# Graph attention layer: first-stage splits on VectorE, and a turned one-hot built by comparison

**Profiler page.** How to read it: one execution, slowest core, us unless ns; L and a number is a source line. 1 busy time by engine, 2 the same in 40 slices (tenths; PEclk the granted TensorE clock), 3 DMA queues, 4 the chain that set the end, 5 groups by cost and what they waited for, 6 DMA issues and landing times. The chain is left out here.

```text
span 6406.2 us, 108567 instructions
## 1 busy us (share of the span) xinstructions
PE 4922.5 (77%) x21118; PEld 2608.4 (41%) x21118; DVE 2885.4 (45%) x8280; ACT 1821.9 (28%) x5579; POOL 4663.3 (73%) x5198
## 2 busy tenths in 40 slices
PE   4588888888888885888888888886777777777776
PEld 3444444444444463444444444443333333333333
DVE  5355565655556574333333333333444444444444
ACT  2244444444444452111111111111222222222222
POOL 7477777777777756777777777776777777777775
PEclk8788888888888867888888888888888888888888
DMA  4544444444444454444444444443444444444443
GB/s 111 155 119 120 120 119 120 120 121 120 119 120 119 120 170 142 124 125 124 124 125 125 124 125 124 124 125 104 130 131 130 132 131 130 132 130 131 132 130 107
DMA packets 491384, 806.56 MB, mean 126 GB/s; under 512 B 169641, under 2 KB 339998, under 8 KB 491326
## 3 DMA queue, kind: packets, MB, share of 16 engines
q0 software_dynamic: 225712, 624.70, 34.5%
q1 hardware_dynamic: 221195, 142.27, 8.0%
q10 hardware_dynamic: 44418, 38.94, 1.9%
HBM read 747.76 MB, written 57.71 MB: 126 GB/s over the span
## 5 line engine op out<-in xcount | busy, mean ns | idle before, releaser
L694 POOL DMA_INDIRECT work<-table,idx x4689 | 4442.2, 947 | 1534.9 <-issue 1288.5
L1064 PE MATMUL wide<-work,hots 128*64 128x256 f32 (+1 forms) x9378 | 2900.1, 463 | 777.4 <-DMA work<-table,idx 584.4
L1064 PEld LDWEIGHTS wide<-work,hots 128*64 128x64 f32 x9378 | 1423.4, 163 | 1908.5 <-issue 1366.8
L1647 DVE TENSOR_TENSOR sums<-sums,wide 128x128 f32 x782 | 225.8, 289 | 2053.6 <-PE wide L1080 1912.2
L787 ACT ACTIVATE group_sums<-wide 64x256 f32<-64x256 f32 (+1 forms) x1173 | 444.6, 379 | 1929.7 <-PE wide L1069 1916.5
L1069 PE MATMUL wide<-heads 64*64 64x256 f32 (+1 forms) x2346 | 859.8, 451 | 0.0
L1634 DVE TENSOR_SCALAR hots<-wide,rel_cols,heads 128x64 f32<-128x64 f32 x3126 | 810.7, 334 | 93.9 <-DVE sums L1647 89.5
L1080 PE MATMUL wide<-ident,group_sums 64*128 64x64 f32 x2346 | 384.3, 244 | 126.7 <-ACT group_sums L787 106.3
L1069 PEld LDWEIGHTS wide<-heads 64*64 64x64 f32 x2346 | 243.4, 145 | 573.0 <-issue 573.0
L1469 DVE TENSOR_TENSOR work<-work,wide 128x1024 f32<-128x1024 f32 x391 | 464.7, 1216 | 4.9 <-ACT wide L826 0.7
L1080 PEld LDWEIGHTS wide<-ident,group_sums 64*128 64x128 f32 x2346 | 232.4, 138 | 438.7 <-issue 413.8
(11 more groups left out here) (195 smaller groups left out, 3501.4 us busy)
## 6 DMA issues: line engine op xcount, KB each, us to landing
heads<-table SPq DMA_DIRECT2D x1173, 64.0 KB
work<-table,idx POOLq DMA_INDIRECT x4689
table<-work SPq DMA_DIRECT2D x48, 264.0 KB, 2.7
table<-heads ACTq DMA_DIRECT2D x129, 96.0 KB
heads<-table SPq DMA_DIRECT2D x129, 96.0 KB, 2.5
out<-heads ACTq DMA_DIRECT2D x129, 96.0 KB
work<-in_x SPq DMA_DIRECT2D x48, 256.0 KB, 3.7
work<-in_x SPq DMA_DIRECT2D x20, 512.0 KB, 4.2
```

Of the source, the lines that this page charges most:

```text
L694: pool.indirect_dma_start(gathered(blk.slot, widths[r])[0:blk.rows, c, 0:row_widths[r]], None, tables[r], bass.IndirectOffsetOnAxis(ap=idx ...
L1064: mm = pe.matmul(banks[2 + half][0:WINDOW, 0:widths[r]], hot[blk.slot][0:rows, c * WINDOW:(c + 1) * WINDOW], gathered(blk.slot, widths[r]) ...
L1647: dve.tensor_tensor(win, win, new, ALU.add).then_inc(R[r]["added"], 1)
```

**Old kernel.**

- median of 3 executions: 6412.65 us (6412.09 to 6417.97)
- profiled execution: 6408.08 us, span 6406.2 us
- busy, whole span: TensorE 4922.5 us (77%), GpSimd 4663.3 (73%), VectorE 2885.4 (45%), ScalarE 1821.9 (28%)
- granted TensorE clock, mean: 0.831
- first stage, up to the first pick of round 0: about 300 us
- first round: about 300 to 2310 us, 131 blocks
- VectorE scaling of one group's gathered rows (L1469): 391 times, mean 1216 ns
- ScalarE copy of the turned one-hot (L803): 391 times, mean 582 ns

**Task.**

```python
h = einsum('ni,hio->hno', x, W)
attn_src, attn_dst = h . a_src, h . a_dst                 # per head and node
e = exp(leaky_relu(attn_src[:, src] + attn_dst[:, dst], 0.2) - max)
out = segment_sum(e / segment_sum(e, dst)[dst] * h[:, src], dst)   # round 0
x1 = layernorm(x + out + x)
# rounds 1 and 2: h = x1 @ W1; agg = segment_sum(w * h[src], dst); a second such
# product and sum, concatenations with one root row, a last product, layernorm
```

**Modification.** First stage: the three bf16 pieces and the self scores are made by VectorE in three wide parts of the node range (batches 0 to 27, 28 to 43, 44 to 49) instead of by GpSimd batch by batch; both kinds of scores of all nodes stay in SBUF until then. The scatter stands on GpSimd without batches in front of it; the reload comes at batch 32, and the turns into columns stand between the products from batch 36 on. The offset of each edge in its window is subtracted in rows, and stored as bf16 rows in DRAM (`rel_flat`).

First round: the turned one-hot is no longer the bf16 one-hot turned by TensorE and copied by ScalarE. The offsets are loaded as rows, repeated on 64 partitions, and compared with the partition's number. The plain one-hot is written as fp32 into its final buffer by VectorE instead of as bf16 and then copied by ScalarE.

```diff
 def load_adst(blk):                      # SyncE
     ...
+    at_least(sp, hotT_ready, blk.b - 1)
+    sp.sem_inc(waited, 1)
+    sp.dma_start(rel_row[s][:, 0:n * P], rel_flat[bass.ds(blk.chunk * P, n * P)].partition_broadcast(WINDOW)).then_inc(rel_in[s], 16)
-def hot16_rows(blk):                     # VectorE
-    n, rows = sum(blk.sizes), blk.rows
-    at_least(dve, hotT_turned, blk.group)
-    at_least(dve, R[0]["hot_ready"], blk.b)
-    dve.sem_inc(waited, 1)
-    one_hot(0, blk, hot16, hot16_ready)
+def hot_rows(blk):
+    n, s = sum(blk.sizes), blk.slot
+    at_least(dve, R[0]["group_done"], (blk.b - 1) * BLOCK_GROUPS)
+    dve.sem_inc(waited, 1)
+    one_hot(0, blk, hot[s], R[0]["hot_ready"])
+    dve.wait_ge(rel_in[s], 16 * (blk.turn + 1))
+    dve.sem_inc(waited, 1)
+    dve.tensor_scalar(hotT[s][:, 0:n * P], rel_row[s][:, 0:n * P], row_no[HALF:P, 0:1], None, ALU.is_equal).then_inc(hotT_ready, 1)
 def attend(last, blk, nxt):              # VectorE
     ...
     if nxt:
-        hot16_rows(nxt)
+        hot_rows(nxt)
     if blk:
         dve.wait_ge(prob_ready, blk.b * 3 + 1)
         ...
 def attend(last, blk, nxt):              # TensorE
     ...
-    for q in range(min(2, ahead)):
-        turn_hot(nxt, q)
     if blk:
         pe.wait_ge(R[0]["hot_ready"], blk.b + 1)
+        pe.wait_ge(R[0]["self_hot"], blk.b + 1)
         pe.wait_ge(prob_ready, blk.b * 3 + 2)
     sum_scaled(0)
     if ahead:
         pick(nxt, 0)
-    if ahead > 2:
-        turn_hot(nxt, 2)
 def softmax(last, blk, nxt):             # ScalarE
     ...
-        if nxt and q < len(nxt.sizes):
-            copy_turned(nxt, q)
     ...
     if nxt:
-        copy_hot(nxt)                    # ended with the cast of hot16 to hot
+        prepare(nxt)
# first stage
+def split_part(part):                    # VectorE: parts of 56, 32 and 10 tiles
+    lo, hi = tiles_of(part)
+    ...
+    dve.wait_ge(p0_row, PARTS0[part][1])
+    dve.tensor_copy(piece[0], full).then_inc(p0_split, 1)
+    ...
-            for bt in FIRST:             # GpSimd
-                split_row0(bt)
-                if bt.b == SCATTER_AT:
-                    scatter_runs(0)
-                if bt.b == SCATTER_AT + 2:
-                    scatter_runs(1)
+            scatter_runs(0)
+            scatter_runs(1)
 for bt in FIRST:                         # TensorE
     mm_x(bt)
     ...
+    if COLS_AT <= bt.b < COLS_AT + ROWT:
+        turn_cols(bt.b - COLS_AT)
```

More of the change, by code:

```diff
@@ L162, in build @@
     X0, ROWS0, ROWS1 = 4, 3, 5
-    SPLIT = 9
-    SCATTER_AT, RELOAD_AT = 34, 42
+    RELOAD_AT, COLS_AT = 32, 36
+    STORE_REL_AT = 44
+    PARTS0 = [(0, 28), (28, 44), (44, FULL_TILES // T0 + 2)]
+    STORE_PARTS_AT = [34, 47]
     FIRST = [Batch(b, b % 2, b // 2, b * T0 * P, T0, P) for b in range(FULL_TILES // T0)]
@@ L168, in build, with first_stored, tiles_of @@
         FIRST.append(Batch(b, b % 2, b // 2, t * P, 1, P if t < FULL_TILES else LAST_NODES))
-    def first_stored(sems, eng):
+    def first_stored(sems, parts, eng):
         for s in range(ROWS0):
-            eng.wait_ge(sems[s], 32 * len(range(s, len(FIRST), ROWS0)))
+            eng.wait_ge(sems[s], 16 * len(range(s, len(FIRST), ROWS0)))
+        eng.wait_ge(parts, 16 * (len(PARTS0) + 1))
+    def tiles_of(part):
+        lo, hi = PARTS0[part]
+        return FIRST[lo].n0 // P, FIRST[hi - 1].n0 // P + FIRST[hi - 1].tiles
     FINISH = [Batch(b, b % ROWS1, b // ROWS1, b * T1 * P, T1, P) for b in range(FULL_TILES // T1)]
@@ L207, in build @@
         flat_w, flat_fv = dram("flat_w", (FLAT, 1)), dram("flat_fv", (FLAT, 1))
+        rel_flat = dram("rel_flat", (CPAD * P,), BF16)
         sums = sb("sums", [P, KB * N])
@@ L258, in build @@
         REC = 32
+        SELVES = 2800
         sums3 = sums[:, :].rearrange("p (k n) -> p k n", k=KB)
@@ L267, in build @@
         prob_p = [banks[4 + s][:, 288:288 + BLOCK * H] for s in (0, 1)]
-        self_prob_p = [banks[s][HALF:P, 0:BLOCK_GROUPS * H] for s in (0, 1)]
-        def turned16(half):
-            return banks[half][0:WINDOW, 0:GROUP * P // 2].bitcast(BF16)
+        self_prob_p = [banks[0][HALF:P, s * 32:s * 32 + BLOCK_GROUPS * H] for s in (0, 1)]
         def gathered(slot, width):
@@ L299, in build @@
         base_f = take(ROWT * P // GROUP)
-        base_all = take(ROWT * P // GROUP)
         self_from, self_to = take(GROUPS), take(GROUPS)
-        self_all = take((FULL_TILES + 1) * H).rearrange("p (t h) -> p t h", h=H)
+        base_wide = take(ROWT * P)
         take = carve(work)
@@ L307, in build @@
         x_t = [take(T0 * D).rearrange("p (t k n) -> p t k n", t=T0, k=KB) for s in (0, 1)]
[L308 to L312, removed]
+        row0 = [take(T0 * TW).rearrange("p (t f) -> p t f", t=T0) for s in range(ROWS0)]
+        NT = FULL_TILES + 1
+        take = carve(heads)
+        adst_all = take(NT * 2 * H).rearrange("p (t a) -> p t a", t=NT)
+        rec_all = take(NT * AX // 2).rearrange("p (t a) -> p t a", t=NT)
+        rec16 = rec_all.rearrange("p t a -> p (t a)").bitcast(BF16).rearrange("p (t a) -> p t a", t=NT)
+        left_all, both_all = (take(NT * H).rearrange("p (t h) -> p t h", t=NT) for _ in range(2))
+        rel16 = take(ROWT * P // 2).bitcast(BF16)
+        STAGED = NT * (4 * H + AX // 2) + ROWT * P // 2
+        take = carve(heads[HALF:P, STAGED:N - SELVES])
+        hotT = [take(BLOCK * P // 2).bitcast(BF16) for s in (0, 1)]
+        rel_row = [take(BLOCK * P // 2).bitcast(BF16) for s in (0, 1)]
+        adst_rec = [take(BLOCK_GROUPS * AX // 2) for s in (0, 1)]
+        adst = [rec.bitcast(BF16) for rec in adst_rec]
         plain_src, plain_dst = idx[0][:, 0:1], idx[1][:, 0:1]
@@ L336, in build @@
         x1_in = [take(D).rearrange("p (t f) -> p t f", t=1) for s in (0, 1)]
-        assert take(0).shape[1] == 0
-        take = carve(heads[HALF:P, N - 4096:N])
+        take(SELVES)
+        take = carve(heads[HALF:P, N - SELVES:N])
         selves = [take(BLOCK_GROUPS * GW) for s in (0, 1)]
@@ L342, in build @@
         self_mask, self_w = take(GROUPS), take(GROUPS)
-        assert x1_in[1].shape[1] == 1 and 3 * D * KB + CPAD < N - 4096
         def self_rows(slot, width):
@@ L385, in build @@
             R[r]["rows"] = [sem(f"r{r}_rows{s}") for s in (0, 1)]
-            R[r]["self_hot"] = sem(f"r{r}_self_hot") if r else None
+            R[r]["self_hot"] = sem(f"r{r}_self_hot")
         self_rows_in = [sem(f"self_rows_in{s}") for s in (0, 1)]
         adst_in = [sem(f"adst_in{s}") for s in (0, 1)]
-        hot16_ready, hotT_turned, hotT_copied, adst_done = sem("hot16_ready"), sem("hotT_turned"), sem("hotT_copied"), sem("adst_done")
+        hotT_ready, adst_done = sem("hotT_ready"), sem("adst_done")
+        rel_in = [sem(f"rel_in{s}") for s in (0, 1)]
+        parts_out = sem("parts_out")
         adst_group = sem("adst_group")
@@ L431, in build @@
         N_ROW_DMAS = 4 * 3 + 2
-        N_CONSTS = 14
-        RUNS_ZERO, ROWS_ZERO = 3, 7
+        N_CONSTS = 12
+        RUNS_ZERO, ROWS_ZERO, TILE_SET = 3, 7, 8
+        SPLIT = 6
         PACKED = 2 * PLACE_BITS + 6
@@ L461, in store_row0, with store_part @@
                 s = bt.b % ROWS0
-                sp.wait_ge(p0_split, SPLIT * bt.b + SPLIT)
-                sp.dma_start(nodes(table1, bt), row0[s][0:bt.rows, 0:bt.tiles, 0:TW]).then_inc(p0_out[s], 16)
-                sp.dma_start(nodes(table_dst, bt), dst_rec[s].rearrange("p (t a) -> p t a", t=T0)[0:bt.rows, 0:bt.tiles, :]).then_inc(p0_out[s], 16)
+                sp.wait_ge(p0_row, bt.b + 1)
+                sp.dma_start(nodes(table1, bt), row0[s][0:bt.rows, 0:bt.tiles, :]).then_inc(p0_out[s], 16)
+            def store_part(part):
+                lo, hi = tiles_of(part)
+                sp.wait_ge(p0_split, part * SPLIT + SPLIT)
+                whole = min(hi, FULL_TILES)
+                sp.dma_start(table_dst[lo * P:whole * P, :].rearrange("(t p) a -> p t a", p=P), rec_all[:, lo:whole, :]).then_inc(parts_out, 16)
+                if hi > whole:
+                    sp.dma_start(table_dst[whole * P:N, :], rec_all[0:LAST_NODES, whole, :]).then_inc(parts_out, 16)
             def load_runs(tile, flat, done):
@@ L493, in _ @@
             sp.wait_ge(rows_zero, RUNS_ZERO)
+            sp.wait_ge(w0_in, 16 * KB)
+            sp.wait_ge(a_in, 32)
             load_runs(run_d, dst, run_in)
             load_runs(run_s, src, run_in)
-            load_runs(run_w, edge_weight, run_in)
             for bt in FIRST[2:X0]:
                 load_x(bt)
+            load_runs(run_w, edge_weight, run_in)
             for bt in FIRST:
@@ L504, in _ @@
                     load_rows()
+                if bt.b == STORE_REL_AT:
+                    sp.wait_ge(rows_f, 3)
+                    sp.dma_start(rel_flat.rearrange("(k p e) -> p k e", p=P, e=P), rel16.rearrange("p (k e) -> p k e", k=ROWT)).then_inc(w_saved, 16)
+                if bt.b in STORE_PARTS_AT:
+                    store_part(STORE_PARTS_AT.index(bt.b))
```

(128 more changed lines are left out.)

47 lines of the change are left out of this document (19 added, 28 removed).

**Outcome.** The edit cost 2.0% of the run time.

The changed kernel takes 6540.72 us (median of 4, 6538.54 to 6549.69) against 6412.37 us for the kernel before (median of 4): the ratio is 1.0202, 95% interval 1.0185 to 1.022. It is slower by 128 us.

The account below looks back on a forecast made before the run. The prediction took GpSimd's gathers to set the first round's pace before, and a new wait to add 1.8 us over 131 blocks. 6412 - 70 (first stage) + 236 (first round) = 6580 us, range 6400 to 6700 us.

Parts of the forecast that it names:

- First stage: First stage: GpSimd's splits hold up products while VectorE packs; about 16 batches of 3.2 us caught up, 70 us taken off.
- The gathers set the period before: First round: GpSimd's gathers set the 15.35 us period, 15.0 at least, so removed turns and copies are worth little.
- The delay: First round: VectorE's one-hot waits for the last block's third sum; next sum starts 3.1 us after it; 0.8 a block left.
- what is given back: First round, each block: 0.81 us of TensorE waiting for the top and about 1.1 us of turns and copy waits.
- The clock: First round: if TensorE's idle 3 us bring the lower clock, eight matmuls take 3.60 us, not 1.96, 1.6 more.
- The forecast's other side: First round: fast compare and TensorE's slack absorb the wait, only the first stage counts: 6340 us; faster by over 0.2%: 0.19.

**Why the prediction came out right, and which of its terms did not.**

Said blind: 6580 us, range 6400 to 6700, slower, because VectorE's plain one-hot would wait for a sum of the last block ahead of the scalings. Measured: 6541 us. The mechanism and the direction were right. That the round's total came so close was partly luck, as two of its terms missed in opposite directions.

**Main cause.** The changed first round writes the next block's plain one-hot directly into the buffer that the last block's third sum still reads, and does so ahead of scaling the current block's rows. VectorE waits 4.0 us a block, the next sum starts 3.24 us after the last one where it started 0.40 us after it, and TensorE, with its turns gone, idles that long and runs that sum at the lower clock (eight matmuls in 3.58 us, 1.96 before). The round's period (one block of 12 gathers) goes from 15.35 to 17.02 us, 219 us over 131 blocks. With the one-hot alone moved behind the scalings, all else kept, the kernel took 6331 us. With the wait kept and TensorE given 16 useless turns to do in it, it took 6348 us. Either part of the cause, taken away, takes nearly all the loss away.

**First stage, forecast 70 us less: 90 us less.** The step was that small GpSimd splits hold the products up while VectorE packs, and that about 16 batches of 3.2 us would be caught up. The stretch from 50 to 75 us went from 18 to 131 matmuls. With the splits put back on GpSimd, each batch's store waiting for them, it fell to 24 and the first gather came 68 us later; the other 22 of the 90 us are the rest of the stage's changes together. The forecast's own product is 51 us; no row stood behind the 70, and its nearness to 68 is luck. What the 51 left out is the rate: it counted 95 matmuls in 25 us, as once the packing was over, and the freed products ran at 131. With the splits back, a cast of 16 elements a partition took 2.76 us in the mean between 30 and 95 us, beside VectorE's packing (6.35 us the longest), and 0.20 us later. The Trainium skill, GPSIMD Engine Reference, section Specifications, says that GpSimd shares its SBUF interfaces with VectorE and contends with its instructions that have two SBUF inputs or run in a 2-port mode; these rows agree.

**The gathers set the period before, so the removed work is worth little: right.** In the kernel before, the gathers' busy and issue time, 451.6 and 135.2 us for 477 of them, is 14.8 us a block (the forecast said 15.0), and the wait for TensorE adds 0.6. With the wait out of the way and all turns and copies still gone, the period was 15.44 us, against 15.35 us before.

**The delay, forecast 0.8 us a block beyond what is given back: 0.2 us.** The delay itself was well sized: the next sum was to start 3.1 us after the last one and starts 3.24 us after it, with a compare of 0.62 us instead of 0.9 and more time between the instructions. What was missed is slack. In the mean of the steps from 1000 to 1650 us the changed kernel waits 2.77 us longer there than the kernel before; 1.16 us come back between the block's first and second sum, where turns and copy waits stood (forecast 1.1), 0.84 ahead of the top's turn (forecast 0.81), and 0.60 between that turn and the next sum, which the forecast put at nothing. That leaves 0.17 us. A run says the same: with the clock held up by the 16 turns, the 3.24 us of delay cost 15.54 - 15.35 = 0.19 us a block. This is a term that was mis-sized.

**The clock, forecast 1.6 us where it falls, and taken as 1.0: 1.48 us, in every step counted.** The sum behind the wait took 3.60 us in the mean against 1.96 in the kernel before, slow in all 37 steps counted. With TensorE kept busy through the wait the granted clock of the stretch from 1000 to 1610 us rose from 0.80 to 0.93 and the period fell from 17.02 to 15.54 us. The forecast used it as a possible addition to the delay; it is nine tenths of the loss in this order, with the delay there first. The step's slack was then used up by the delay; what the lower clock would cost without the delay was not measured. The Trainium skill, TensorE: Matmul & The Clock Gate, section HAM oscillation, describes a loop whose recurring wait, there for a DMA, takes TensorE back to its lower clock, so that every step starts slow. The trace agrees in kind, with 3.58 us behind a wait of 3.24 us and 2.00 us behind the filled one.

**The size of the sum.** 1.8 us a block was forecast, 0.8 of delay and 1.0 of clock; 1.67 was measured, about 0.2 and 1.5. Too much delay and too little clock nearly cancel. In all it was -70 and +236 against -90 and +219, and the total came out 39 us below the forecast. The forecast's other side, that slack absorbs the wait and the time is 6340 us, did not come, but half of it is true: slack does absorb nearly all of the wait, and with the clock kept up the kernel took 6348 us. It had left out the clock.

**What the runs corrected on the way.** The same wait put alone into the kernel before cost only 92 us (6504 us), where 200 had been expected: in that kernel TensorE turned the one-hot inside the wait, the next sum came about 2.5 us after the last and ran at the lower clock in 22 of 39 steps, and the granted clock was 0.91. In the changed kernel with the compare moved ahead of the wait, the delay was the same, TensorE had nothing to do in it, that sum was slow in all 39 steps, the clock was 0.79, and the period 16.27 in place of 15.88 us.

**What to carry to other kernels.**

When a value is written straight into its final buffer instead of through a staging copy, look for who still reads that buffer at the place in program order where the write now stands; here a write of 0.95 us, placed ahead of 4.5 us of scalings instead of behind them, cost 210 us, most of it through TensorE's clock. Work taken off an engine that is not the limit can cost time, if it filled a wait and kept TensorE's clock up: read the mean time of the same matmul before and after, not only the count. And small GpSimd work that others wait for is worth moving away from a stretch in which long VectorE instructions follow each other without a break: here 18 GpSimd instructions filled 25 us.

**What the runs showed of the hardware.**

- The same eight matmuls took 1.96 to 2.01 us or 3.2 to 3.8 us, and less often a time in between. Sixteen turns of a constant (1.94 us in most steps) in a stretch of 3.24 us kept the sum behind it at 2.00 us in all 41 steps from 1000 to 1650 us; with the stretch left empty it was slow in all 37, and with an empty stretch of 2.47 us in all 39.
- Adding a wait to a kernel raised its clock: the kernel before with the wait ran its first round at 0.91 of full clock, against 0.84 without. Its third group's sum was fast in 29 of 39 steps, where it had been in 4 of 41, and its first group's in 17 of 39, where it had been in 41 of 41. Why was not tried.
- The compare of 64 x 1536 bf16 values against a value per partition took 0.62 us, the one-hot of 128 x 768 fp32 values from a broadcast 0.95 us.
- With the splits back on GpSimd, operations on 16 elements a partition, 0.20 to 0.28 us each in the mean once VectorE's packing was over, took up to 6.35 us beside VectorE instructions of 2.2 us that stood one behind the other; many of them took 2.0 to 2.2 us, close to one such instruction.
